# A convolution and routed-weights kernel: its own flag for the branch, set-up in parts of 8, 8, 16 and 32 heads, and the strips' low parts on VectorE

**Trace summary.** The page is one execution under the profiler, slowest core; times in us unless marked ns, Lnnn a source line. Parts: engine busy times, 40 slices in busy tenths (PEclk is TensorE's granted clock), DMA queues, the critical chain, the costliest instruction groups (busy, mean ns, idle before and its releaser), DMA issues.

```text
span 1328.5 us, 22396 instructions
## 1 busy us (share of the span) xinstructions
PE 1205.8 (91%) x6284; PEld 1054.8 (79%) x6285; DVE 985.6 (74%) x612; ACT 292.0 (22%) x288; POOL 346.3 (26%) x167
## 2 busy tenths in 40 slices
PE   0399999999999969899999989999997996999886
PEld 0299999999999967687878868788886885888775
DVE  7675368833665339999969999877879959959970
ACT  1243333333333311111121111211111121111111
POOL 5233333333333312211222221222221121121220
PEclk9999999999999989999999999999998997999898
DMA  7257787889877749766757766665766656656421
GB/s 193 67 180 223 221 282 245 242 284 280 271 250 234 244 127 223 174 167 165 174 149 175 174 172 160 171 166 140 184 147 150 165 136 159 161 148 158 109 72 42
DMA packets 154823, 238.59 MB, mean 180 GB/s; under 512 B 14098, under 2 KB 112530, under 8 KB 154770
## 3 DMA queue, kind: packets, MB, share of 16 engines
q1 hardware_dynamic: 90866, 134.60, 39.4%
q10 hardware_dynamic: 63904, 103.31, 26.5%
HBM read 170.46 MB, written 70.03 MB: 181 GB/s over the span
## 4 chain that ended last, share of the span: by engine, by line
issue 77%; POOL 14%; DVE 4%; PE 3%; DVEq 1%; POOLq 1%; ACT 0%
POOL t_split L367 6%; POOL u_split L374 6%; PE prod_ps L1035 3%; DVE wt L807 2%; DVE wt L803 1%; DVEq L886 0%; DVE turned L798 0%; POOL big L356 0%; DVEq L867 0%; DVE raw L796 0%; POOL big L355 0%; POOL big L360 0%; POOL big L359 0%; POOLq L363 0%; POOLq L376 0%
## 5 line engine op out<-in xcount | busy, mean ns | idle before, releaser
L1035 PE MATMUL prod_ps<-wt,u_split 128*128 x3312 | 771.9, 395 | 57.2 <-DVE wt L807 40.8
L1035 PEld LDWEIGHTS prod_ps<-wt,u_split 128*128 128x128 f32 x3312 | 632.6, 191 | 196.2 <-issue 63.9
L976 PE MATMUL prod_ps<-t_split,u_split 128*128 128x400 f32 (+7 forms) x2304 | 376.1, 320 | 10.9 <-issue 10.4
L976 PEld LDWEIGHTS prod_ps<-t_split,u_split 128*128 128x128 f32 x2304 | 362.8, 190 | 21.0 <-issue 10.7
L374 POOL TENSOR_TENSOR u_split<-plain,u_split 128x1024 fp32r<-128x1024 f32 x69 | 169.6, 2458 | 651.0 <-ACT u_split L484 651.0
L798 DVE STREAM_TRANSPOSE turned<-raw 128x2048 f32<-128x2048 f32 x64 | 262.5, 4102 | 2.2
L807 DVE TENSOR_TENSOR wt<-turned,wt 128x2048 f32 (+1 forms) x64 | 236.4, 3694 | 9.6 <-DVE wt L803 9.2
L367 POOL TENSOR_TENSOR t_split<-strip,t_split 128x1024 fp32r<-128x1024 f32 x64 | 155.7, 2433 | 286.9 <-ACT t_split L427 286.9
L860 DVE STREAM_TRANSPOSE plain<-xn 128x1024 f32<-128x1024 f32 x69 | 145.7, 2111 | 86.8 <-POOL u_split L374 80.6
L491 ACT COPY res<-prod_ps 128x1024 f32<-128x1024 f32 x69 | 70.1, 1017 | 477.9 <-issue 318.1
L772 DVE TENSOR_TENSOR u_split<-turned_ps,u_split 128x1024 fp32r<-128x1024 f32 x64 | 78.0, 1219 | 123.0 <-ACT u_split L433 123.0
(11 more groups left out here) (157 smaller groups left out, 120.0 us busy)
## 6 DMA issues: line engine op xcount, KB each, us to landing
raw<-in_L_cond_weight_dram SPq DMA_DIRECT2D x256, 256.0 KB, 4.7
xn<-x_dram ACTq DMA_DIRECT2D x138, 256.0 KB, 2.8
out_dram<-res ACTq DMA_DIRECT2D x138, 256.0 KB
x_in<-in_x_dram SPq DMA_DIRECT2D x64, 512.0 KB, 4.7
strip<-kpad_dram SPq DMA_DIRECT2D x64, 512.0 KB, 5.9
x_dram<-x_in ACTq DMA_DIRECT2D x64, 512.0 KB, 6.1
kpad_dram<-kmat SPq DMA_DIRECT2D x4, 64.0 KB, 5.0
c_sb<-in_L_cond_C_dram SPq DMA_DIRECT2D x1, 32.0 KB, 2.2
```

The lines of the kernel that those rows point to most:

```text
L976: ins = T.matmul(acc[:, lo:hi], u[:, lhs, m, :], t[:, rhs, lo - P * m:hi - P * m], start=(m == 0 and (lhs, rhs) == (0, 0)), stop=(P * m + ...
L1035: ins = T.matmul(prod_ps[:, s, HALF * half:HALF * half + HALF], u_split[s][:, lhs, c, :], wt[:, bass.ds(at_buf + at_w, HALF)], start=(c == ...
```

**Timings so far.**

| stretch, us | what runs | PE busy | DVE busy | ACT busy | POOL busy | PEclk |
|---|---|---|---|---|---|---|
| 0 to 60 | set-up | 8.54 | 48.60 | 15.04 | 25.71 | 1.00 |
| 60 to 120 | first heads | 57.89 | 37.23 | 21.97 | 21.33 | 1.00 |
| 120 to 200 | heads | 80.00 | 37.17 | 26.03 | 26.70 | 1.00 |
| 200 to 300 | heads, matrix pieces | 99.44 | 69.61 | 31.43 | 36.54 | 1.00 |
| 300 to 400 | heads | 100.00 | 57.67 | 30.89 | 37.32 | 1.00 |
| 400 to 500 | heads, turn to layer two | 88.02 | 42.32 | 26.83 | 29.19 | 0.95 |
| 561 to 1328 | layer two | 714.78 | 635.80 | 130.51 | 154.90 | 0.96 |

**Computes.**

```python
# x: (128, 64, 1024); length: (128,) in 78..907; adapter: (128,) in 0..15; weight: (16, 1024, 1024)
def layer0(u, log_dt, C, log_A_real, A_imag, D, length):
    dt = exp(log_dt); Cc = C[..., 0] + 1j * C[..., 1]
    A = -exp(log_A_real) + 1j * A_imag                 # (64 heads, 64 states)
    dtA = A * dt[:, None]
    Ct = Cc * (exp(dtA) - 1.0) / A
    K = 2.0 * einsum('hn,hnl->hl', Ct, exp(dtA[:, :, None] * arange(1024))).real
    y = irfft(rfft(u, n=2048) * rfft(K, n=2048)[None], n=2048)[..., :1024]   # causal convolution
    y = y + u * D[:, None]
    return y * (arange(1024)[None, :] < length[:, None])[:, None, :]

x = x + layer0(x, ..., length)
x = x + einsum('bsi,boi->bso', x, weight[adapter])
```

**Modification.** The flag that picks the branch gets a tile of its own, computed by one more matmul and read without the table. The heads are set up in parts of 8, 8, 16 and 32; the first two before the filter stage, the others inside it, with all their products on VectorE. The filters are made in groups of 8, 8, 16, 16 and 16 heads, the last three in heads 8, 17 and 18. The rest of the table of routes is made in heads 1 to 3. The low parts of the strips move from GpSimd to VectorE. The first matrix's pieces move from heads 18, 21, 24, 27 to 23, 26, 29, 32.

```diff
-GROUPS = 4
-GH = H // GROUPS
+PART_AT = (0, 8, 16, 32, H)
+GROUP_AT = (0, 8, 16, 32, 48, H)
+GROUPS = len(GROUP_AT) - 1
...
-        FILTERS_AT = {8: 1, 9: 2, 10: 3}
-        FIRST_MATRIX_AT = (18, 21, 24, 27)
+        STARTS_AT, TILES_AT = 1, 3
+        FILTERS_AT = {8: 2, 17: 3, 18: 4}
+        STORES_AT = {10: 2, 20: 3, 21: 4}
+        LAST_PIECE_AT = 24
+        FIRST_MATRIX_AT = (23, 26, 29, 32)
         SECOND_MATRIX_AT = (42, 46, 50)
-        LATE_LOADS = 28
+        LATE_LOADS = 30
...
     # GpSimd
-            for hs in (FIRST, OTHERS):
+            def decay_rates(hs):
...
                 nc.gpsimd.tensor_tensor(big[5][:, hs, :], rate, sa, ALU.mult).then_inc(decays, 1)
                 nc.gpsimd.tensor_tensor(big[6][:, hs, :], rate, sb, ALU.mult).then_inc(decays, 1)
-                if hs == OTHERS:
-                    nc.gpsimd.tensor_tensor(big[0][:, hs, :], turns, sa, ALU.mult).then_inc(phases, 1)
-                    nc.gpsimd.tensor_tensor(big[4][:, hs, :], turns, sb, ALU.mult).then_inc(phases, 1)
-            with pool.Fori(0, H // BUFS) as pair:
-                for s in range(BUFS):
-                    pool.wait_ge(t_high, pair * BUFS + s + 1)
-                    nc.gpsimd.tensor_tensor(t_split[s][:, 1, :], strip[s][:, ::-1], t_split[s][:, 0, :], ALU.subtract
-                                            ).then_inc(t_low, 1)
+            pool.wait_ge(pars_ready, 1)
+            decay_rates(PARTS[0])
+            pool.wait_ge(e1_ready, 1)
+            decay_rates(PARTS[1])
...
     # VectorE, set-up
+            phase_products(0)
+            sine_phase(0)
+            cosine_phase(0)
+            second_phase(0)
             dve.wait_ge(routed, 1)
+            V.tensor_scalar(long_flag[0:1, :], long_ps[0:1, :], 1.0, None, ALU.min).then_inc(long_ready, 1)
+            go(V.tensor_copy(ranks[:, :], route_ps))
+            go(V.tensor_copy(cols[0:NA, 13:14], cols_ps[0:NA, :]))
+            scaled_sine(0)
+            scaled_cosine(0)
+            first_factor(0)
+            second_factor(0)
...
+            phase_products(1)
+            sine_phase(1)
+            add_skip(0)
+            cosine_phase(1)
+            second_phase(1)
+            scaled_sine(1)
+            scaled_cosine(1)
+            first_factor(1)
+            second_factor(1)
...  # counts and ranks of the routes as before, add_skip(1) among them
+            filter_low(0)
+            rows_low(0)
+            link(V.tensor_scalar(mask, step_row[:, :], len_f[:, 0:1], None, ALU.is_lt))
...
     # VectorE, filter stage
+            def filter_low(h):
+                t = t_split[h % BUFS]
+                dve.wait_ge(t_high, h + 1)
+                V.tensor_tensor(t[:, 1, :], strip[h % BUFS][:, ::-1], t[:, 0, :], ALU.subtract).then_inc(t_low, 1)
...
                 for h in range(H):
                     if h:
                         filtered(h - 1, width)
+                    if h + 1 < H:
+                        filter_low(h + 1)
...
                     if h + 1 < H:
                         rows_low(h + 1)
-                    if h in meanwhile:
-                        meanwhile[h]()
+                    if h == STARTS_AT:
+                        copy_rows()       # 2 small copies
+                    if h == STARTS_AT + 1:
+                        tile_marks()      # some 20 small operations
+                    if h - 1 in FILTERS_AT:
+                        add_skip(FILTERS_AT[h - 1])
+                    factors(h)            # part 2 in heads 3 to 7, part 3 in heads 9 to 16
+                    if h == TILES_AT:
+                        make_table()
                 filtered(H - 1, width)
-            dve.wait_ge(table_ready, 1)
-            long_ = dve.value_load(table[0:1, LONG_AT:LONG_AT + 1], min_val=0, max_val=1)
+            dve.wait_ge(long_ready, 1)
+            long_ = dve.value_load(long_flag[0:1, 0:1], min_val=0, max_val=1)
...
     # TensorE
+            T.matmul(long_ps[0:1, :], scal[:, 5:6], ones[:, 0:1], start=True, stop=True).then_inc(routed, 1)
...
             def filter_stage(width):
+                pe.wait_ge(e1_ready, 2)
+                make_filters(1)
                 for h in range(H):
...
                     products(h, width, 0, 0)
...
+                    if h == 0:
+                        pe.wait_ge(k_copied, 2)
+                    if h == STARTS_AT + 1:
+                        pe.wait_ge(rows_copied, 1)
+                    if h == TILES_AT + 1:
+                        pe.wait_ge(table_ready, 1)
                     if h + 1 < H:
                         turn_head(h + 1)
                     pe.wait_ge(u_low, h + 1)
                     products(h, width, 1, 0)
+                    if h == STARTS_AT:
+                        starts_and_rows()
+                    if h == TILES_AT:
+                        tile_rows()
...
-            pe.wait_ge(table_ready, 1)
-            long_ = pe.value_load(table[0:1, LONG_AT:LONG_AT + 1], min_val=0, max_val=1)
+            pe.wait_ge(long_ready, 1)
+            long_ = pe.value_load(long_flag[0:1, 0:1], min_val=0, max_val=1)
...
     # ScalarE
             with nc.allow_non_contiguous_dma(reason="rows of 1 to 4 KB"):
+                rows_high(0)
+                copy_filters(1)
                 filter_high(0)
-                rows_high(0)
```

More of the change, by code:

```diff
@@ L90, in cond_resid_kernel @@
         len_f = place("len_f", [1], F32)
-        table = place("table", [LONG_AT + 1], I32)
+        table = place("table", [TABLE], I32)
+        long_flag = place("long_flag", [1], I32)
         live = place("live", [L // 4], I32)
@@ L124, in cond_resid_kernel @@
         picked = place("picked", [SLOTS], F32)
-        rows = place("rows", [LONG_AT + 1], F32)
+        rows = place("rows", [TABLE], F32)
+        ranks = place("ranks", [2 * NA], F32)
         d_col = place("d_col", [H], F32)
@@ L175, in cond_resid_kernel @@
         routed = sem("routed")
+        long_ready = sem("long_ready")
+        rows_copied = sem("rows_copied")
         tiles_counted = sem("tiles_counted")
@@ L277, in _ @@
                     load_strip(h)
+                store_filters(1)
                 quarters = [(0, PIECES - 1, q) for q in range(4)] + [(1, k, q) for k in range(PIECES) for q in range(4)]
                 for h in range(BUFS, H):
[L281 to L287, removed]
+                    if h - 2 in STORES_AT:
+                        store_filters(STORES_AT[h - 2])
+                    if h in GROUP_AT:
+                        sp.wait_ge(k_stored[GROUP_AT.index(h)], 16)
                     load_strip(h)
@@ L290, in _ @@
                         load_rows(h + 2)
-                    if GH <= h < GH + 4:
+                    if h == LAST_PIECE_AT:
+                        sp.wait_ge(k_stored[GROUPS - 1], 16)
+                    if LAST_PIECE_AT <= h < LAST_PIECE_AT + 4:
                         load_quarter(*quarters.pop(0))
@@ L346, in _ @@
             nc.gpsimd.nop().then_inc(consts_ready, 1)
-            pool.wait_ge(pars_ready, 1)
-            for hs in (FIRST, OTHERS):
+            def decay_rates(hs):
                 n = hs.stop - hs.start
-                rate, turns = (pars[:, i, hs].unsqueeze(2).to_broadcast([P, n, RB]) for i in range(2))
+                rate = pars[:, 0, hs].unsqueeze(2).to_broadcast([P, n, RB])
                 sa = steps_a[:, :].unsqueeze(1).to_broadcast([P, n, RA])
@@ L412, in copy_filters @@
                 act.wait_ge(k_made, g + 1)
-                nc.scalar.mul(km[:, HALF * g:HALF * g + HALF], turned_ps[0:RA, g_buf(g), 0:HALF], 2.0
+                lo, hi = RB * GROUP_AT[g], RB * GROUP_AT[g + 1]
+                at_ps = lo % HALF
+                nc.scalar.mul(km[:, lo:hi], turned_ps[0:RA, g_buf(g), at_ps:at_ps + hi - lo], 2.0
                               ).then_inc(k_copied, 1)
-            decay(FIRST, 2)
+            decay(PARTS[0], 2)
             for i, g in enumerate(PHASE):
-                sine(FIRST, g, 3 + i)
+                sine(PARTS[0], g, 3 + i)
             copy_filters(0)
-            decay(OTHERS, 4)
+            for i, g in enumerate(PHASE):
+                sine(PARTS[1], g, 6 + i)
+            decay(PARTS[1], 4)
             def filter_high(h):
@@ L453, in _ @@
                         store_x1(h - 1)
-                    if h in SINES_AT:
-                        sine(OTHERS, PHASE[SINES_AT[h]], 6 + SINES_AT[h])
+                    if h == 5:
+                        sine(PARTS[2], PHASE[0], 9)
+                        sine(PARTS[2], PHASE[1], 10)
+                    if h == 6:
+                        sine(PARTS[2], PHASE[2], 11)
+                        decay(PARTS[2], 6)
+                    if h == 11:
+                        sine(PARTS[3], PHASE[0], 12)
+                    if h == 12:
+                        sine(PARTS[3], PHASE[1], 13)
+                    if h == 13:
+                        sine(PARTS[3], PHASE[2], 14)
+                    if h == 14:
+                        decay(PARTS[3], 8)
```

(136 more changed lines are left out.)

48 lines of the change are left out of this document (20 added, 28 removed).

**Predicted.** Bounds: serial set-up to the first product, then TensorE at 6.54 us a head. First product 22 us earlier, less 6 given back, gives 16 to 18 us; forecast 1311.5 us, range 1305 to 1319.

**Effect.** Change in run time: -1.5%.

The changed kernel takes 1309.54 us (median of 4 runs, 1306.43 to 1310.14) against 1329.59 us for the kernel before (4 runs, 1327.49 to 1330.40): 20.05 us less, a ratio of 0.9848 with a 95% interval of 0.9834 to 0.9862. Its profiled execution is the one of 1306.43 us, span 1304.5 us; the one of before took 1330.15 us, span 1328.5 us. So the spans of the two traces lie 24.0 us apart and the medians 20.05.

A forecast was written before the change was run, and what follows sets the result against it.

The forecast's parts named there:

- the new last wait: Set-up: the first product waits last for factors of heads 8 to 15, near 37 us; first product near 40.
- four terms: Filter stage costs: about 1 us in head 0, 1.5 in head 1, some 3 for routing matmuls, 1 for table chain.
- way to a loss: Heads 1 to 16: VectorE's backlog stops TensorE 1.5 us each, entry costs 4.5 us again; about 1333 us; slower 0.03.
- beside GpSimd the subtraction takes 3.14 us, alone 0.69: Set-up: VectorE's factor subtraction is slower beside GpSimd's multiplying; with 8 heads, first group's taps near 31 instead of 45.09 us.
- about 4.5 us to enter the branch: Set-up: after the table, TensorE reads the flag and enters until 62.11 us; with its own flag this runs beside factors.
- given back: some 6 us: Costs of routing and table work moved into the filter stage, taken off the 22 us gain, leaving 16 to 18.
- About 1 us in head 0 for low parts behind the routing chain: Head 0: VectorE's routing chain stands before the first low parts, so the head waits about 1 us.
- About 1.5 us in head 1 for VectorE's own entry into the branch: Head 1: waits about 1.5 us for VectorE to enter its branch.
- Some 3 us for the routing matmuls: Filter stage: the routing matmuls move into TensorE's stream and cost some 3 us.
- About 1 us for the table chain beside factor work: Heads 2 to 4: the table chain beside factor work may cost 1 us.
- VectorE's backlog would not stop TensorE: Filter stage: low parts bring VectorE's standing load to 3.7 of 6.54 us a head; backlog drains, TensorE shouldn't stop.

The follow-up runs named there:

- second comparison: The changed kernel with no edit, timed once more beside the kernel before: 1307.06 us against 1329.46, ratio 0.9840.

**Why the prediction was right, and where its terms were not.**

**The forecast.** It was 1311.5 us with 1305 to 1319; 1309.54 us was measured, 20.05 us below the kernel before (22.4 us in a second comparison). The direction and the place of the gain hold: the filter stage lasts 425.9 us after and 426.0 before, the second layer 827.6 and 828.2. The first product starts at 38.71 us instead of 62.11, and these 23.40 us are the main cause of the whole gain; 22 were forecast, by the same path. The factors of heads 8 to 15, forecast as the new last wait near 37 us, are done at 36.20, and their matmuls and ScalarE's work follow.

**How close, and why in part by luck.** The forecast took some 6 us off the 22 for costs inside the filter stage, and wrote 16 to 18 us. Its four terms add up to 6.5 us, so its own working gives 15.5 us and 1313.9 us. By the traces nothing was given back on balance: the stage ends 23.5 us earlier. The time still came within 2 us of the forecast, because the forecast took 17.9 us and not 15.5, and because the medians moved by 20.05 us only. The forecast's way to a loss, 16 stops of TensorE of 1.5 us each and a second entry into the branch of 4.5 us, adds up to about 1336 us and not 1333; no such stop came.

**What the 23.4 us are made of.** In the kernel before, the first filters' taps are ready at 45.09 us and the first product starts 17.02 us after that; in the changed one the taps are ready at 30.54 and the product starts 8.17 us after. So 14.55 us come before the taps and 8.85 us behind them.

- 9.95 us before the taps is VectorE waiting for GpSimd. With GpSimd's four wide products taken out of the old set-up, and everything else ahead of the taps left as it was, the taps were ready at 35.14 us.
- The other 4.60 us before the taps (35.14 less 30.54) go with a first part of 8 heads and not 16. No run changed that alone.
- 7.23 us behind the taps is the flag. With its own flag as the only change, the old kernel's first product started 9.79 us behind its taps (45.13 to 54.92) instead of 17.02. It ran 5.27 us faster by the medians. Part of this can be had another way: with only the low parts moved to VectorE, the old kernel's first product started 4.17 us earlier, since the table was done earlier. With its own flag the branch no longer waits for the table, so these 4.17 us are not to be added to the 7.23.
- The 1.6 us that are left of the 8.85 were not separated. In the new set-up the table's place weighs far more than that: with the table made ahead of the branch again, the first product started at 50.32 us and the kernel was only 9.80 us faster than before instead of 20.05.

**The step "beside GpSimd the subtraction takes 3.14 us, alone 0.69" held.** VectorE waits for GpSimd's instruction to end: four VectorE operations of two kinds, subtractions of 0.69 us alone and scalar operations of 0.42 to 0.43, took 2.88 to 3.14 us beside products of 2.95 to 3.22 us, and each ended 0.28 to 0.55 us after such a product. Two of them, in the kernel before:

```profile
24.71 2.95 POOL L355 TENSOR_TENSOR big<-pars,steps_a 128x1536 f32<-128x1536 f32 x1
25.07 3.14 DVE L656 TENSOR_TENSOR big<-big,big 128x512 f32<-128x512 f32 x1
...
27.62 3.22 POOL L356 TENSOR_TENSOR big<-pars,steps_b 128x1536 f32<-128x1536 f32 x1
28.13 2.99 DVE L662 TENSOR_SCALAR big<-big 128x512 f32<-128x512 f32 x1
```

Operations on 8 or 16 elements a partition took 2.2 us beside a low part of 2.4 us. The Trainium skill, page "SBUF — State Buffer", section "Who interferes with whom", says that the two engines' shared port pair is an exclusive lock, held for a whole instruction. The traces agree, for a subtraction with both inputs in SBUF and for copies and scalar operations. The same section says that a VectorE instruction with at most one input in SBUF does not contend, outside the modes that use both port pairs. The row's low part, which reads one input from PSUM, took 1.2 us in every kernel, beside GpSimd or not, and that agrees as well.

**The step "about 4.5 us to enter the branch" held in kind, and its size was high.** Behind the last table matmul the entry took 3.22 us in the old kernel with its own flag and 3.36 us in the new kernel with the table in the set-up. Where the branch waited for VectorE's table, the product followed the table's end by 4.55 us in the kernel before, by 4.54 with the low parts moved to VectorE and by 5.36 without GpSimd's wide products; no run shows what makes that difference. The Trainium skill, page "Runtime: NRT & Kernel Launch", section "Instruction fetch mechanics", says that a taken branch to a target outside the fetched window has to wait for it to be fetched; no run here separates that from reading the flag.

**The step that failed is "given back: some 6 us".** It was the sum of four costs inside the filter stage.

- About 1 us in head 0 for low parts behind the routing chain: 0. The first pass took 3.66 us and the transposes of the next head 1.97, and the row's low part was ready at 42.61 us, 1.2 us ahead of its matmuls at 43.85. The same pass and transposes take 2.04 and 1.10 us one head later. At that pace TensorE would have wanted the low part near 41.5 us and waited some 1.1 us for it, an estimate from these rows. So the cost stayed out because TensorE began slowly, which the forecast did not count on: that is luck.
- About 1.5 us in head 1 for VectorE's own entry into the branch: 0. VectorE's entry did take 4.03 us, to 47.30, but from the first product to the second transposes inside the stage there are 10.94 us (11.14 in a second trace), and 10.92 before.
- Some 3 us for the routing matmuls: 1.7 us, two heads of 7.41 us instead of 6.55.
- About 1 us for the table chain beside factor work: 0; the only wait of TensorE that the trace has in the stage is the 1.4 us ahead of its first product.

And a gain was missed that pays for the 1.7 us: with GpSimd idle, VectorE's matrix pieces no longer come late. The small operation that opens each piece took 2.36 us on average before and 0.48 us after. These delays cost the old kernel 1.83 us in the stage. Putting the low parts back on GpSimd in the new kernel brought 0.89 us of it back, with 1.63 us in head 0 besides: 2.55 us by the traces, 2.2 us by the differences to before (17.82 us against 20.05). So moving the low parts to VectorE, which the forecast priced at nothing, is a gain, though it adds 1.21 us a head to VectorE. In the old kernel, as the only change, it was worth 5.08 us by the medians; by the trace the stage ended 6.50 us earlier, 4.17 of it from the set-up, where GpSimd's first low parts held up the table.

**VectorE's load and TensorE.** The forecast said that VectorE's backlog would not stop TensorE, and in the changed kernel it stopped it not once. Neither the width of the parts nor the low parts on GpSimd stops it by itself. In the kernel before, with factor work for 48 heads at a time and GpSimd at the low parts, the heads with factor work took 6.53 to 6.56 us behind the first; in the changed kernel with the low parts back on GpSimd they took 6.54 to 6.55 but for the one with routing matmuls. TensorE did stop where the products for 48 heads were added to VectorE's work in the old order and GpSimd kept the low parts: three times for 1.3 to 1.5 us, and of 9.41 us earlier start only 3.13 us were left in the time. In each of those heads one operation was 2.1 to 2.2 us longer beside GpSimd, which is more than TensorE stood. So without GpSimd's low parts these stops would probably not have come, an estimate that no run tests. Whether the smaller parts were needed is open as well.

**What stays open.** In every kernel the trace's stage end moved more than the median: 23.5 against 20.05 and 23.3 against 22.4 for the changed kernel, 13.6 against 9.8 with the table back in the set-up, 7.6 against 5.3 with the flag alone. Part of it is that the traced execution of before, at 1330.15 us, is 0.6 to 1.7 us above the medians that the kernels are compared with. Besides, the second layer, whose code is the same, lasts 827.6 to 830.0 us in the traces, and the runs of one kernel spread by 1.4 to 4.6 us. That is as large as these differences, so the rest is not assigned to a cause.

**What to carry to other kernels.**

Before moving work to GpSimd to spare VectorE, look for VectorE operations of unlike size that all last as long as the GpSimd instruction beside them: those are waits, and they count where the chain is serial. Give a branch a flag of its own as early as the inputs allow, and put what remains of its table behind the branch, in places where a pipelined engine meets it later. When set-up work is folded into a stage bound by TensorE, count what VectorE owes within one head before its next low part or masked copy is due, with its waits for GpSimd in the count.

**What the runs showed of the hardware that was not expected.**

- Tiny operations are held like large ones. A copy of 128x8 elements took 2.24 us beside GpSimd's subtraction, and 0.17 us alone.
- The wait goes the other way too. GpSimd's low part took 2.37 us as a rule and 3.57 us while VectorE multiplied 128x1536 elements.
- TensorE's first pass of 12 products took 3.66 us and a pass of 12 in the next head 2.04 us, with a granted clock of 1.00 (of 2.4 GHz) in the records of both stretches, 38.7 to 43.8 and 43.8 to 63 us. Before that first pass the engine had run 1.06 us of filter matmuls at 36.25 and had then waited 1.40 us.
